# Reordering an attention and feed-forward kernel: values, sums and the output projection between the batches

**Profiler page.** The page is one execution under the profiler, slowest core; times in us unless marked ns, Lnnn a source line. Parts: engine busy times, 40 slices in busy tenths (PEclk is TensorE's granted clock), DMA queues, the critical chain, the costliest instruction groups (busy, mean ns, idle before and its releaser), DMA issues.

```text
span 395.6 us, 5481 instructions
## 1 busy us (share of the span) xinstructions
PE 358.4 (91%) x1982; PEld 268.0 (68%) x1982; DVE 233.3 (59%) x367; ACT 167.5 (42%) x311; POOL 148.5 (38%) x167
## 2 busy tenths in 40 slices
PE   4998958789986999999999987789999999999895
PEld 2998833224874888887789976423278888888684
DVE  0075855657326559999052458476653557999525
ACT  1337345356422257675101335445532326767300
POOL 6035368574920002424105335556566001242400
PEclk8799968999995999999999999699999999999999
DMA  7955133600023634436129242335003043343002
GB/s 228 406 205 167 56 102 109 233 5 0 2 91 109 263 108 125 140 114 214 75 63 330 72 162 76 112 78 209 1 0 108 0 158 109 119 147 107 27 2 106
DMA packets 25324, 46.82 MB, mean 118 GB/s; under 512 B 3026, under 2 KB 16722, under 8 KB 24018
## 3 DMA queue, kind: packets, MB, share of 16 engines
q1 hardware_dynamic: 22706, 45.28, 33.4%
q10 hardware_dynamic: 2592, 1.20, 1.1%
HBM read 36.37 MB, written 2.10 MB: 97 GB/s over the span
## 4 chain that ended last, share of the span: by engine, by line
PE 72%; DVE 10%; issue 6%; ACT 4%; POOL 3%; DMA 3%; SPq 0%; DVEq 0%; ACTq 0%
PE bank L1266 10%; PE bank L1267 10%; PE bank L980 6%; PE bank L981 5%; PE bank L982 5%; PE bank L1002 5%; PE bank L1111 3%; PE bank L1296 3%; PE bank L1122 3%; PE bank L1297 3%; PE bank L1098 3%; PE bank L1271 3%; DVE nrm L797 2%; DMA raw<-in_cond_w_dram 2%; PE bank L987 1%
## 5 line engine op out<-in xcount | busy, mean ns | idle before, releaser
L1266 PE MATMUL bank<-arena,wf 128*128 128x512 f32 x176 | 68.5, 389 | 0.0
L1267 PE MATMUL bank<-arena,wf 128*128 128x512 f32 x176 | 68.5, 389 | 0.0
L682 POOL TENSOR_SCALAR_AFFINE_SELECT ring<-ring 128x512 f32<-128x512 f32 x64 | 40.0, 651 | 26.0 <-ACT ring L544 25.8
L544 ACT ACTIVATE ring<-bank 128x512 f32<-128x512 f32 x64 | 34.8, 604 | 35.5 <-PE bank L1098 35.5
L703 POOL TENSOR_TENSOR xc<-slots,xc 128x512 fp32r<-128x512 f32 x8 | 11.0, 1376 | 86.5 <-ACT xc L589 86.5
L777 DVE TENSOR_REDUCE mx<-bank 128x4 f32<-128x512 f32 (+1 forms) x48 | 30.5, 675 | 17.8 <-PE bank L1061 14.4
L572 ACT ACTIVATE wf<-stage 128x512 fp32r<-128x512 int32 x32 | 19.8, 630 | 47.5 <-PE bank L1271 40.4
L1266 PEld LDWEIGHTS bank<-arena,wf 128*128 128x128 f32 x176 | 33.0, 188 | 6.9
L1267 PEld LDWEIGHTS bank<-arena,wf 128*128 128x128 f32 x176 | 33.0, 188 | 6.9
L937 DVE SCALAR_TENSOR_TENSOR slots<-slots 128x512 f32<-128x512 f32 x22 | 34.6, 1574 | 0.8
L797 DVE RECIPROCAL nrm<-bank 128x128 f32<-128x128 f32 x32 | 28.4, 919 | 10.0 <-PE bank L1122 10.0
(11 more groups left out here) (143 smaller groups left out, 812.5 us busy)
## 6 DMA issues: line engine op xcount, KB each, us to landing
stage<-in_gu_q_dram SPq DMA_DIRECT2D x22, 512.0 KB, 3.5
stage<-in_dn_q_dram SPq DMA_DIRECT2D x10, 512.0 KB, 3.3
stage<-in_cond_w_dram SPq DMA_DIRECT2D x4, 1024.0 KB, 8.7
arena<-arena SPq DMA_DIRECT2D x32, 128.0 KB, 2.1
raw<-in_cond_w_dram SPq DMA_DIRECT2D x3, 1024.0 KB, 7.6
arena<-slots SPq DMA_DIRECT2D x16, 128.0 KB, 2.1
stage<-in_c_w_dram SPq DMA_DIRECT2D x2, 1024.0 KB, 4.9
out_dram<-slots SPq DMA_DIRECT2D x8, 256.0 KB, 5.1
```

Of the source, the lines that this page charges most:

```text
L544: nc.scalar.activation(exps(i, s), bank[ST_BANK[(8 * b + n) % 3]][:, :], ACT.Exp, scale=QK_SCALE).then_inc(s_exp, 1)
L682: nc.gpsimd.affine_select(out=p, in_=p, compare_op=ALU.is_ge, fill=0.0, base=0, pattern=[[0, GROUPS], [1, S]], channel_multiplier=-1).then ...
L1266: mm(ps[w][:, :], wt[:, w, k, :], xb[:, 0, k, :], start=(k == 0), stop=False)
L1267: mm(ps[w][:, :], wt[:, w, k, :], xb[:, 1, k, :], start=False, stop=(k == KB - 1))
```

**Old kernel.**

| | before |
|---|---|
| median of 3 runs | 397.14 us (397.09 to 399.73) |
| profiled execution, its own time | 397.66 us |
| span of its trace | 395.6 us |
| PE busy | 358.4 us (91%) |
| DVE / ACT / POOL busy | 233.3 / 167.5 / 148.5 us |
| share of PE in the chain that ended last | 72% |
| TensorE clock granted, mean | 0.957 of full speed |

**Task.**

```python
def attn(x):                      # x: (8, 128, 512), after the adapter einsum('bsi,boi->bso', x, w[ids])
    q, k, v = heads(x @ wq.T), heads(x @ wk.T), heads(x @ wv.T)   # 32, 8 and 8 heads of 16
    q, k = rope(q), rope(k)
    s = q @ k.T / 4.0             # causal; with 128 tokens the other masks leave all in
    return (softmax(s) @ v) @ wo.T

x = x + attn(adapter(x))
h = x @ W.T + b + 2 * (x @ loraA[ids] @ loraB[ids])
lin = lambda h, n: h @ ((q[n] - 7.5) * scale[n] * 0.005).T + 0.02 * (h @ A[n] @ B[n])
x = x + lin(silu(lin(h, "gate")) * lin(h, "up"), "down")
```

**Patch.**

- In the attention, the values of the batch before come after its second pair of score tiles, the sums after the first, and the values of the batch itself before its fourth pair. The ring waits for both, so the semaphore `s_pused` becomes `s_sums` and `s_vals` is waited for too. Batches 2 and 3 have two `keep_warm(2)` each instead of three.
- TensorE's wait for the last rotation and the last value tile comes after the first pair; ScalarE evacuates the value tile after the second of the four query groups in the second pair of batches.
- The normalisation and the low part of batch 0 move from GpSimd to VectorE, and VectorE's order of maxima, reciprocals and products changes.
- The output projection is done for two batches at a time (256 columns), the first two as soon as their low parts are there. The `keep_warm` of 8 matmuls before it goes.
- In the first half `resident_lo(1)` stands before the residual additions, and `resident_lo(2)` after the low part of `loraBp`.
- The loads of the low-rank tables move behind those of the shift rows and the second layer's weights.
- ScalarE converts the third down chunk before the high part of the last hidden tile.

```diff
@@ -44,15 +44,15 @@
 FIRST = 12
 ST_ORDER = [0, 4, 2, 6, 1, 5, 3, 7]
 ON = NB - 1 + GROUPS
-LOW = 1 + GROUPS
-
+LOW = NB - 1
+
+V_AT = (GROUPS - 1, 1)
 EVACUATE_AT = 4
 SPLIT_AT = 3
-LOW_AT = 6
 RING = I_TILES
 
 
-WARM = (12, 2, 8)
+WARM = (12, 2)
 
 
 def adaln_attn_ffn(nc, xT, ids, cond_w, proj_w, wo_w, c2_w, c2_b, c2_A, c2_B, gu_q, dn_q, scales,
@@ -246,7 +246,7 @@
         s_onlast = sem("s_onlast")
         s_ahi = sem("s_ahi")
         s_ST = sem("s_ST")
-        s_pused = sem("s_pused")
+        s_sums = sem("s_sums")
         s_exp = sem("s_exp")
         s_x1 = sem("s_x1")
         s_x1hi = sem("s_x1hi")
@@ -369,9 +369,9 @@
                 load_shift(1)
                 pack_q(1, 2)
                 pack_q(1, 3)
-                load_lora()
                 load_shift(2)
                 load_w2()
+                load_lora()
                 if i:
                     load_shift(3)
                 else:
@@ -501,8 +501,10 @@
                     for j in range(GROUPS):
                         q_hi(h, j)
                         q_pair(h, j)
-                    act.wait_ge(s_cos, (2 * i + h + 1) * UNITS)
-                    nc.scalar.activation(slots[:, 3, pair_tokens(h)], proj_out(PROJ - 1, h), ACT.Copy).then_inc(s_vT, 1)
+                        if j == V_AT[h]:
+                            act.wait_ge(s_cos, (2 * i + h + 1) * UNITS)
+                            nc.scalar.activation(slots[:, 3, pair_tokens(h)], proj_out(PROJ - 1, h),
+                                                 ACT.Copy).then_inc(s_vT, 1)
 
                 input_hi(0)
                 if i == 0:
@@ -540,7 +542,8 @@
                         s = 8 * b + n
                         act.wait_ge(s_ST, i * 32 + s + 1)
                         if s >= RING:
-                            act.wait_ge(s_pused, i * 8 + (s - RING) // 4 + 1)
+                            act.wait_ge(s_sums, i * 8 + (s - RING) // 4 + 1)
+                            act.wait_ge(s_vals, i * 8 + (s - RING) // 4 + 1)
                         nc.scalar.activation(exps(i, s), bank[ST_BANK[(8 * b + n) % 3]][:, :], ACT.Exp,
                                              scale=QK_SCALE).then_inc(s_exp, 1)
                 attention_hi(NB - 2)
@@ -606,8 +609,9 @@
                         hidden_hi(n - 2)
                 tanh(I_TILES - 1)
                 hidden_hi(I_TILES - 2)
+                convert(I_TILES + 2)
                 hidden_hi(I_TILES - 1)
-                for m in range(I_TILES + 2, W_CHUNKS):
+                for m in range(I_TILES + 3, W_CHUNKS):
                     convert(m)
 
         @block.gpsimd
@@ -657,26 +661,10 @@
                     nc.gpsimd.tensor_tensor(wow[:, 1, k, :], raw_wo[:, k, :], f(wow[:, 0, k, :]),
                                             ALU.subtract).then_inc(s_wolo, 1)
 
-                def normalise(b):
-                    pool.wait_ge(s_pv, i * (NB - 1) + b + 1)
-                    pool.wait_ge(s_rec, i * 16 + 4 * b + 4)
-                    nc.gpsimd.tensor_tensor(nrm[:, b % 2, :], pv[:, :], nrm[:, b % 2, :], ALU.mult).then_inc(s_on, 1)
-
-                def attention_lo(b):
-                    pool.wait_ge(s_ahi, i * ON + b + 1)
-                    nc.gpsimd.tensor_tensor(att[:, 1, :, S * b:S * b + S],
-                                            nrm[:, b % 2, :].rearrange("p (j n) -> p j n", j=GROUPS),
-                                            f(att[:, 0, :, S * b:S * b + S]), ALU.subtract).then_inc(s_alo, 1)
-
                 for b in range(NB):
                     for n in range(NKV):
                         if i == 0 and b < 2 and n % 4 == 0:
                             wo_lo(2 * b + n // 4)
-                        if b == 2 and n == 0:
-                            normalise(0)
-                        if b == 2 and n == LOW_AT:
-                            attention_lo(0)
-
                         pool.wait_ge(s_exp, i * 32 + 8 * b + n + 1)
                         p = exps(i, 8 * b + n).rearrange("p (j q) -> p j q", j=GROUPS)
                         nc.gpsimd.affine_select(out=p, in_=p, compare_op=ALU.is_ge, fill=0.0, base=0,
@@ -789,11 +777,9 @@
 
                 def reciprocal(b, j):
                     if j == 0:
-                        dve.wait_ge(s_pused, i * 8 + 2 * b + 2)
-                        if b == 2:
-                            dve.wait_ge(s_alo, i * LOW + 1)
-                        if b == 3:
-                            dve.wait_ge(s_alo2, 2 * i + 1)
+                        dve.wait_ge(s_sums, i * 8 + 2 * b + 2)
+                        if b > 1:
+                            dve.wait_ge(s_alo2, i * LOW + b - 1)
                     nc.vector.reciprocal(nrm[:, b % 2, S * j:S * j + S], bank[1][:, S * j:S * j + S]).then_inc(s_rec, 1)
 
                 def store_values(h):
@@ -858,18 +844,26 @@
                                             nrm[:, b % 2, :].rearrange("p (j n) -> p j n", j=GROUPS),
                                             f(att[:, 0, :, S * b:S * b + S]), ALU.subtract).then_inc(s_alo2, 1)
 
-                for b in range(NB):
-                    if b == 3:
-                        normalise(1)
-                    read_next(2)
-                    read_next(2 if b == 0 else 1)
-                    for at in (0, 2):
-                        if b == 3 and at == 2:
-                            attention_lo(1)
-                        if b:
-                            reciprocal(b - 1, at)
-                            reciprocal(b - 1, at + 1)
-                        read_next(2)
+                def reciprocals(b, js):
+                    for j in js:
+                        reciprocal(b, j)
+
+                read_next(8)
+                read_next(2)
+                reciprocals(0, (0, 1))
+                read_next(1)
+                reciprocals(0, (2, 3))
+                read_next(2)
+                read_next(2)
+                normalise(0)
+                read_next(2)
+                reciprocals(1, (0, 1))
+                read_next(1)
+                reciprocals(1, (2, 3))
+                attention_lo(0)
+                normalise(1)
+                reciprocals(2, (0, 1, 2, 3))
+                attention_lo(1)
                 normalise(2)
                 attention_lo(2)
                 b = NB - 1
@@ -880,19 +874,18 @@
                     dve.wait_ge(s_rec, i * 16 + 4 * b + j + 1)
                     nc.vector.tensor_tensor(nrm[:, b % 2, S * j:S * j + S], bank[0][:, S * j:S * j + S],
                                             nrm[:, b % 2, S * j:S * j + S], ALU.mult).then_inc(s_onlast, 1)
+                if i == 0:
+                    resident_lo(1)
                 for k in range(KB):
                     dve.wait_ge(s_wo, i * KB + k + 1)
                     nc.vector.tensor_tensor(xres[:, k, :], bank[4 + k][:, :], xres[:, k, :],
                                             ALU.add).then_inc(s_x1, 1)
-                if i == 0:
-                    resident_lo(1)
-                if i == 0:
-                    resident_lo(2)
                 dve.wait_ge(s_lbhi, i + 1)
                 nc.vector.scalar_tensor_tensor(out=loraBp[:, 1, :], in0=loraB[:, :], scalar=LORA_SCALE,
                                                in1=f(loraBp[:, 0, :]), op0=ALU.mult,
                                                op1=ALU.subtract).then_inc(s_lblo, 1)
                 if i == 0:
+                    resident_lo(2)
                     dve.wait_ge(s_lzero, 1)
                 for b in range(NB):
                     dve.wait_ge(s_lh, i * NB + b + 1)
@@ -1122,7 +1115,7 @@
                         last = mm(bank[1][32 * m:32 * m + 32, :], ones2[:, c, :],
                                   exps(i, 8 * b + ST_ORDER.index(2 * m + c)),
                                   start=(c == 0), stop=(c == 1), tile_position=(0, 32 * m))
-                    last.then_inc(s_pused, 1)
+                    last.then_inc(s_sums, 1)
 
                 def turn_values(h):
                     n = ORDER.index(("vt", h, 0))
@@ -1166,8 +1159,6 @@
                 project(1, 4)
                 project(1, 5)
                 issue(10)
-                pe.wait_ge(s_cos, (2 * i + 2) * UNITS)
-                pe.wait_ge(s_vT, 2 * i + 2)
                 todo = iter(range(FIRST, len(ORDER)))
 
                 def issue_next(count):
@@ -1177,43 +1168,54 @@
                 def pair(b, p):
                     scores_turned(8 * b + 2 * p)
                     scores_turned(8 * b + 2 * p + 1)
+
+                def project_out(h, o):
+                    at = pair_tokens(h)
+                    for j in range(GROUPS):
+                        if h:
+                            pe.wait_ge(s_alo, i * GROUPS + j + 1)
+                        last = split3(bank[4 + o][:, at], wow[:, 0, j, P * o:P * o + P], wow[:, 1, j, P * o:P * o + P],
+                                      att[:, 0, j, at], att[:, 1, j, at], j == 0, j == GROUPS - 1)
+                    if h:
```

(48 more changed lines are left out.)

**Outcome.** The kernel now needs 6.0% less time.

The changed kernel takes 373.88 us (median of 4 runs, 372.7 to 379.53) against 397.12 us before. The ratio is 0.940, with a 95% interval of 0.932 to 0.947. The execution of 379.53 us was in a slower state (mean granted clock 0.968 against 0.982 to 0.986 in the other three) and is not in the ratio. The profiled execution's span fell from 395.6 to 370.7 us, by 24.9 us.

The account below looks back on a forecast made before the run. The prediction took TensorE to bound the kernel nearly everywhere. Its terms, 7.5 + 1.75 + 2 + 4 + 1.2 + 2.7 = 19 us, mostly additive, gave 378 us; it took 379, range 373 to 387.

Parts of the forecast that it names:

- Second layer of the first half: First half, first matmul to the gate's low-rank one: 9.0 us longer than in the second half, 7.5 us gained.
- late residual additions: First half's residual additions: VectorE adds about 2 us late because the round starts before them, taken off the gain.
- The stop before the first pair: Start of the attention: the wait of up to 2.8 us shrinks by perhaps 1 us in each half.
- Shift rows behind the tables: Attention, batch 2: TensorE's 1.75 us idle for shift rows issued behind the low-rank tables goes, first half only.
- Batches 2 and 3: Attention: 1.8 us of waiting and another 1 us of dropped filler, taken as 2 us per half.
- Output projection: The 1.90 us of filler before it become real work: 1.2 us gained in the second half, nothing in the first.
- Down stages: Before the down matmuls: two stops of 1.6 us end with a ScalarE conversion that comes earlier, 2.7 us together.

**Why the prediction was right, and where its steps missed.**

The forecast was 379 us, between 373 and 387, as a sum of 19 us of stops, filler and low clock on TensorE's path. The measured time is 373.9 us, a ratio of 0.940 with an interval of 0.932 to 0.947. The direction and the range hold, but the range by only 0.9 us, which is partly luck: the gain was 23 us, and several terms were mis-sized or stood in the wrong place.

**The main cause.** TensorE set the time before and after. It lost less time standing still, and less at half clock. Of the 24.9 us by which the profiled span fell, its idle time gave 11.6 us and its busy time 13.3 us, as the mean granted clock rose from 0.957 to 0.986 and filler went. By stage, 11.8 us come from the two attentions with their output projections, 8.9 us from the first half's second layer, and 3.7 us from the two down stages.

**Second layer of the first half: right in mechanism, wrong in one link.** The prediction said that 9.0 us were lost to a late round of weight loads and the low clock after it, and that 7.5 us would come back. The second layer went from 24.31 to 15.39 us (8.9 us), and late residual additions cost a wait of 1.89 us, which leaves 7.0 us. With only the early start of the round put back late, the kernel took 380.5 us, 6.6 us more. The prediction also named taking the low-rank weights (loraBp) ahead of the split as a cure. In that run loraBp was early, and TensorE stopped for 5.87 us all the same, now for the copies of the low-rank product (lorah) that stood behind the split on VectorE.

**The stop before the first pair: mis-sized.** The prediction counted 1 us in each half, since ScalarE was still busy. With TensorE's wait and ScalarE's late copy of the value tile put back, the attention lost 3.6 us in the second half and 1.3 us in the first, and the kernel took 378.1 us, 4.3 us more. The first pair and the work behind it did not need that tile. The half clock that the trace before shows behind the stop was the tempting explanation. It was not the larger part: 3.0 of the 3.6 us were the stop. Filling the stop with matmuls on ones in the kernel before made batch 0 of the second half faster by 2.2 us and gained nothing (ratio 1.004), since TensorE then waited 1.69 us for the shift rows of batch 2 (the maxima that a batch's score tiles need) and had the half clock in batches 1 and 2 in their turn.

**Shift rows behind the tables: the wrong half.** The prediction took 1.75 us from the one wait that the trace showed in the first half, and nothing in the second, where it showed 0.20 us. With the low-rank tables put back ahead of the shift rows on SyncE's queue the second half's attention lost 4.7 us, with one stop of 4.11 us, the first lost none, and the kernel took 378.9 us. The queue was blocked for nearly 6 us in both halves before; in the second the slow batches ahead of it hid that. A small wait only said that two chains ended together.

**Batches 2 and 3, and the spreading of values and sums: a saving counted in the wrong batches.** The prediction took 2 us per half out of batches 2 and 3, from 1.8 us of waiting and the dropped filler, and nothing for the new order elsewhere. Without the 1.7 us that the filler before the projection held back, these batches went from 20.15 to 19.51 us in the first half and from 20.16 to 18.84 us in the second: 0.6 and 1.3 us, of which the dropped third filler is 0.9 us. With the values and sums put back side by side, and all else as changed, the kernel took 384.1 us, 10.2 us more, the largest effect of any part. It has two sources. At equal full clock the side-by-side order cost 2.3 us in batch 1 (10.35 against 8.08 us) and some 0.8 us in batch 3, by an estimate some 2.7 us per half, as TensorE stood in more short waits for maxima, exponentials and masked tiles (2.2 against 0.8 us in batch 1). The rest goes with the clock: that kernel had a stretch at half clock in each of three batches of the second half (means 0.84 to 0.85), and the spread order none. Its mean granted clock was 0.953 to 0.966 in four executions, against 0.982 to 0.986 in three of the changed kernel. That the order made the clock fall is likely, but where it falls is not set by the program alone: the same instructions of batch 1 of the first half ran at a mean of 0.80 in one execution and of 1.00 in another, 2.1 us apart. With a third filler given back in batches 2 and 3 the side-by-side kernel took 381.0 us, 3.1 us less though it did more work; the filler's share of that cannot be told from the changes of the clock between executions. At nearly the changed kernel's mean clock (0.984 against 0.986) its profiled execution still took 379.3 us against 372.7, and 1.7 us of that is the filler. The Trainium skill (TensorE: Matmul & The Clock Gate, "A second HAM failure mode: psum-queue depth-cycling") describes a kernel whose short idle times between groups of matmuls make the clock go back and forth between its two levels. The traces agree only in part: no stop in the second half's attention of the side-by-side kernel was longer than 1.0 us, and the clock fell three times; in the changed kernel the longest there was 1.03 us, and it did not fall.

These 10.2 us are not a share of the gain. The kernel before had its values and sums side by side too and had full clock in batches 1 to 3 of its second half, with a third filler in batches 2 and 3. As far as these runs show, dropping that filler paid only together with the spreading: batches 2 and 3 of the second half took 20.2 us before, 22.1 us side by side without it, and 18.8 us spread without it.

**Output projection: about right.** The second half was forecast 1.2 us ahead; the filler gave 1.7 us back and the projection grew by 0.63 us, which leaves 1.0 us. In the first half the wait for the late additions took it all.

**Down stages: a little under-sized.** Forecast 2.7 us for both halves together by the earlier conversion on ScalarE, measured 1.87 and 1.86 us, and the two stops of 1.6 us are gone.

The single undone parts cost 6.6, 4.3, 5.0 and 10.2 us; with the 3.7 us of the down stages that is 29.8 us, more than the 23 us gained. The parts lean on one another, so their single prices do not add up.

What stays open: what sets where the half clock falls. The changed kernel still has one such stretch in the first half, in batch 0, which takes 11.7 us against 10.3 us before. The granted clock there is 0.50 from 54 us on, and TensorE then waits 1.39 us with the values for masked tiles. In both side-by-side kernels the same batch took 8.7 us at a mean of 1.00. Whether the spread order costs time in this one batch, or the execution decides it, no run tells. Moving the normalisation of batch 0 from GpSimd to VectorE, the projection in two halves, and ScalarE's earlier conversion were not tried by themselves. Each reading of a stage rests on one profiled execution; the medians of the runs agree with them in direction and, to about 2 us, in size.

**What to carry to other kernels.**

A small wait in a trace does not tell that its cause is small: two chains may end together, and the second shows only once the first is shortened. Look at when the releaser was issued and what stood ahead of it in its queue. Before a time is put down to a low clock, find the same batch in a stretch that ran at full clock: here about half of the loss was the order itself. When an instruction is moved ahead of a blocked one, see what else stands behind the blocked one.

**What the runs showed of the hardware.**

- The same instructions can run at either clock. Up to batch 1 of the first half two kernels have one program, and in that batch one execution had a mean granted clock of 0.80 (12.45 us) and the other 1.00 (10.35 us).
- Filler in one stop does not settle the clock of what follows. With 2.7 us of it the granted clock of the second half's batch 0 rose from 0.65 to 1.00, and that of the next two fell from 1.00 to 0.86 and 0.84.
- Halving the columns of a product costs little at full clock: the output projection took 11.62 us as 96 matmuls of 256 columns and 10.99 us as 48 of 512.
